# A GRU scan with its output layer: one PSUM bank for each gate, fewer waits, and another order of TensorE's work

## The diff under test

- Each of r, z, n has a PSUM bank of its own (`ps_gates`, two sets of three banks). The hidden products come as r, then n, then z, each eight tiles of 64 columns.
- The three seeds become one instruction, placed after the tanh of the step before. r is written into the tile of inputs, and the scan that makes `n_pre` takes its factors from PSUM and its addends from SBUF (before, the other way round).
- VectorE waits on one joined semaphore for r and n, and on one for tanh and `addends`.
- The output product is two matmuls of 128 x 256 for four steps, in steps 0 and 1 of four, and has one bank in place of two; its seed and its read-out move.
- Start-up: whole-bank flag products, biases spread from one row, four products of zeros (`keep_warm`), the load of h0 moved to the other DMA queue behind `wi[0]`, and the load of the output weights waits for `wi[0]` in place of `wi[1]`.
- TensorE's loop is three steps, three rounds of eight, five steps; the others keep theirs.

```diff
-            act.dma_start(bias_rows[::B, :], ...)
-            act.dma_start(h_init[:, :], h0).then_inc(s_h0, 16)
+            act.dma_start(bias_row[:, :], ...)
...
+            def seed(s):
+                act.activation(ps_sums[s % 2], inputs[:, s % 2, 1:, :, 1], ACT.Copy).then_inc(s_seed, 1)
...
-                if seeds:
-                    act.wait_ge(s_inputs, t + 2)
-                    seed_z(s + 1)
-                    seed_r(s + 1)
-                act.wait_ge(s_rh, t + 1)
-                act.activation(r[:, :, 1], ps_rh[s % 2][:, 2 * BW::2], ACT.Sigmoid).then_inc(s_r, 1)
-                if seeds:
-                    seed_n(s + 1)
+                act.wait_ge(s_rp, t + 1)
+                act.activation(inputs[:, s % 2, 0, :, 0], ps_r[s % 2], ACT.Sigmoid).then_inc(s_rn, 1)
                 act.wait_ge(s_zp, t + 1)
                 act.activation(factors[:, :, 1], ps_z[s % 2], ACT.Sigmoid, scale=-1.0).then_inc(s_u, 1)
                 for c in range(HALVES):
                     act.wait_ge(s_npre, HALVES * t + c + 1)
-                    act.activation(addends[...], n_pre[...], ACT.Tanh).then_inc(s_n, 1)
+                    act.activation(addends[...], n_pre[...], ACT.Tanh).then_inc(s_addends[c], 1)
+                if not peeled(t, T - 1):
+                    act.wait_ge(s_inputs, t + 2)
+                    seed(s + 1)
...
-                    done = tiles(ps_rh[s % 2][:, ::2], hT[:, c, s % RING, :], wh[:, c], 0, 2 * BW)
-                done.then_inc(s_rh, 1)
+                    done = tiles(ps_r[s % 2], old[:, c], wh[:, c], BW, 2 * BW)
+                done.then_inc(s_rp, 1)
+                for c in range(HALVES):
+                    done = tiles(ps_n[s % 2], old[:, c], wh[:, c], 0, BW)
+                done.then_inc(s_rn, 1)
...
+                return pe.matmul(ps_y, hT[:, c, slot * GROUP:(slot + 1) * GROUP, :].rearrange("p t b -> p (t b)"),
+                                 wt[:, c, :], start=False, stop=True, skip_group_check=True)
...
-                dve.wait_ge(s_r, t + 1)
+                dve.wait_ge(s_rn, 2 * (t + 1))
...
-                    dve.wait_ge(s_n, HALVES * t + c + 1)
-                    if c == 0:
-                        dve.wait_ge(s_kept, t + 1)
+                    dve.wait_ge(s_addends[c], (2 - c) * (t + 1))
...
+            for _ in range(WARM):            # WARM = 3
+                keep_warm()                  # a product of zeros, 128 x 256
             input_product(0, 0, 0)
...
-            for t in range(RING):
+            for t in range(FLAG_STEP + 1):
                 step(t, t, 0)
-            with pe.Fori(1, LOOPS + 1) as i:
+            with pe.Fori(0, ROUNDS) as i:
```

More of the change, by code:

```diff
@@ L46 @@
 LAST = GROUPS - 1
-FLAG_STEPS = 0, 2
+BANK = 512
+FLAG_STEP = 2
 SIDES = 3
 PREPARE = 2
+ROUNDS = (T - FLAG_STEP - 1) // RING
+BIASES = 2 * GATES * BW
+WARM = 3
+BIAS_BANK = 1, 1
 def gru_projection_kernel(nc, xT, x_rows, h0, w_ih, w_hh, w_hz, gate_biases, w_out, b_out, y_rows):
@@ L55, in sb, with pb @@
             return ctx.enter_context(nc.sbuf_tensor(name, shape, F32))
-        def pb(name, width):
-            return ctx.enter_context(nc.psum_tensor(name, [P, 512], F32))[:, 0:width]
+        def pb(name, banks=1):
+            return ctx.enter_context(nc.psum_tensor(name, [P, banks * BANK], F32))
         def sem(name):
@@ L85, in gru_projection_kernel @@
         states = sb("states", [P, BW, 2])
+        hT_init = sb("hT_init", [P, HALVES, B])
         hT = sb("hT", [P, HALVES, RING, B])
-        bias_rows = sb("bias_rows", [P, 2 * GATES * BW])
+        bias_row = ctx.enter_context(nc.sbuf_tensor("bias_row", [1, BLOCKS * BIASES], F32))
         biases = sb("biases", [P, 2, GATES, BW])
         gate_bias = sb("gate_bias", [P, GATES, BW])
-        inputs = sb("inputs", [P, 2, GATES, BW, 2])
+        inputs = sb("inputs", [P, 2, GATES + 1, BW, 2])
         out_bias = sb("out_bias", [P, D])
@@ L102, in gru_projection_kernel @@
         table = sb("table", [P, 1])
[L105 to L110, removed]
+        ps_all = [pb(f"ps_gates{i}", GATES).rearrange("p (g w) -> p g w", g=GATES) for i in range(2)]
+        ps_gates = [g[:, :, 0:2 * BW] for g in ps_all]
+        ps_sums = [g[:, :, 1::2] for g in ps_gates]
+        ps_r, ps_z, ps_n = ([g[:, k, :] for g in ps_sums] for k in range(GATES))
+        ps_biases = ps_all[BIAS_BANK[0]][:, BIAS_BANK[1], 2 * BW:]
+        ps_in = pb("ps_in")[:, 0:GATES * BW]
+        ps_y = pb("ps_y")[:, 0:D]
         s_x = [sem(f"s_x{i}") for i in range(2)]
@@ L131, in gru_projection_kernel @@
         s_inputs = sem("s_inputs")
-        s_seedz = sem("s_seedz")
-        s_seedrh = sem("s_seedrh")
+        s_seed = sem("s_seed")
         s_yseed = sem("s_yseed")
-        s_rh = sem("s_rh")
+        s_rp = sem("s_rp")
         s_zp = sem("s_zp")
-        s_r = sem("s_r")
+        s_rn = sem("s_rn")
         s_u = sem("s_u")
-        s_n = sem("s_n")
-        s_kept = sem("s_kept")
+        s_addends = [sem(f"s_addends{c}") for c in range(HALVES)]
         s_npre = sem("s_npre")
@@ L160, in input_bank @@
         def input_bank(t):
-            return ps_once[:, 0:GATES * BW] if peeled(t, 1) else ps_in
+            return ps_y[:, 0:GATES * BW] if peeled(t, 1) else ps_in
         @block.sync
@@ L180, in _ @@
             sp.dma_start(wi[:, 0].rearrange("p j n -> p (j n)"), w_ih[:, 0, :]).then_inc(s_wi[0], 16)
+            sp.dma_start(h_init[:, :], h0).then_inc(s_h0, 16)
             sp.dma_start(wh[:, 0].rearrange("p j n -> p (j n)"), w_hh[:, 0, :]).then_inc(s_wh[0], 16)
-            sp.wait_ge(s_wi[1], 16)
+            sp.wait_ge(s_wi[0], 16)
             sp.dma_start(wt[:, :, :], w_out).then_inc(s_wo, 16)
@@ L227, in _, with seed_y, step @@
             act.activation(table[:, :], zeros[:, 0:1], ACT.Sigmoid)
[L230 to L253, removed]
-                if seeds:
-                    act.wait_ge(s_inputs, t + 2)
-                    if not known_below(t, 1):
-                        act.wait_ge(s_u, t)
-                    seed_z(s + 1)
-                    seed_r(s + 1)
-                act.wait_ge(s_rh, t + 1)
-                act.activation(r[:, :, 1], ps_rh[s % 2][:, 2 * BW::2], ACT.Sigmoid).then_inc(s_r, 1)
-                if seeds:
-                    seed_n(s + 1)
+            def seed(s):
+                act.activation(ps_sums[s % 2], inputs[:, s % 2, 1:, :, 1], ACT.Copy).then_inc(s_seed, 1)
+            def seed_y():
+                act.activation(ps_y, out_bias[:, :], ACT.Copy).then_inc(s_yseed, 1)
+            def step(t, s, rounds):
+                act.wait_ge(s_rp, t + 1)
+                act.activation(inputs[:, s % 2, 0, :, 0], ps_r[s % 2], ACT.Sigmoid).then_inc(s_rn, 1)
                 act.wait_ge(s_zp, t + 1)
@@ L268, in step @@
                     act.activation(addends[:, c * HW:(c + 1) * HW, 0], n_pre[:, c * HW:(c + 1) * HW, 1],
-                                   ACT.Tanh).then_inc(s_n, 1)
+                                   ACT.Tanh).then_inc(s_addends[c], 1)
+                if not peeled(t, T - 1):
+                    act.wait_ge(s_inputs, t + 2)
+                    if not known_below(t, 1):
+                        act.wait_ge(s_u, t)
+                    seed(s + 1)
                 if known_below(t, 1):
@@ L273, in step @@
                     act.activation(w_abs[:, :, :], wt[:, :, :], ACT.Abs, accum_out=abs_sum[:, :]).then_inc(s_abs, 1)
-            act.wait_ge(s_flags, 4)
+                if peeled(t, FLAG_STEP + 1):
+                    act.wait_ge(s_obias, 16)
+                    act.wait_ge(s_flags, 7)
+                    seed_y()
+                elif s % GROUP == 2 and not known_below(t, GROUP):
+                    act.wait_ge(s_y, 2 * rounds + s // GROUP)
+                    seed_y()
+            act.wait_ge(s_flags, 6)
             act.wait_ge(s_inputs, 1)
-            seed_r(0)
-            seed_n(0)
-            seed_z(0)
+            seed(0)
             for t in range(RING):
-                step(t, t)
+                step(t, t, 0)
             with act.Fori(1, LOOPS + 1) as i:
                 for k in range(RING):
-                    step(RING * i + k, k)
+                    step(RING * i + k, k, i)
             for t in range(T - RING, T):
-                step(t, t % RING)
+                step(t, t % RING, t // RING)
         @block.tensor
@@ L309, in hidden_product @@
             def hidden_product(t, s):
+                old = hT_init[:, :, :] if known_below(t, 1) else hT[:, :, (s - 1) % RING, :]
                 for c in range(HALVES):
@@ L318, in hidden_product, with project @@
+                done.then_inc(s_rn, 1)
                 if known_below(t, 1):
                     pe.wait_ge(s_wz, 16)
-                pe.wait_ge(s_seedz, t + 1)
                 for c in range(HALVES):
-                    done = tiles(ps_z[s % 2], hT[:, c, s % RING, :], wh_z[:, c], 0, BW)
+                    done = tiles(ps_z[s % 2], old[:, c], wh_z[:, c], 0, BW)
                 done.then_inc(s_zp, 1)
```

(98 more changed lines are left out.)

16 lines of the change are left out of this document (7 added, 9 removed).

## What the kernel has to compute

```python
def cell(h, x):                      # 32 steps, one after the other
    gi = x @ W_ih + b_ih
    gh = h @ W_hh + b_hh
    i_r, i_z, i_n = jnp.split(gi, 3, axis=-1)
    h_r, h_z, h_n = jnp.split(gh, 3, axis=-1)
    r = jax.nn.sigmoid(i_r + h_r)
    z = jax.nn.sigmoid(i_z + h_z)
    n = jnp.tanh(i_n + r * h_n)
    return (1.0 - z) * n + z * h
...
scale = jnp.mean(jnp.abs(weight))
w_t = jnp.clip(jnp.round(weight / (scale + EPS)), -1.0, 1.0)
x + einsum('bsi,oi->bso', hidden_states, w_t * scale) + bias
```

## Where the time went without the edit

| | us |
|---|---|
| time, median of 3 runs (lowest, highest) | 89.48 (89.29, 89.54) |
| profiled execution, its own time | 89.63 |
| its span | 87.6 |
| busy: TensorE / VectorE / ScalarE | 63.7 / 58.8 / 45.9 |
| a step in the middle: from `ps_rh`'s first product (49.47) to the next (51.79) | 2.32 |
| a step near the end (77.35 to 79.64) | 2.29 |
| the first hidden product starts (end of the start-up) | 8.90 |
| the granted TensorE clock in all stretches | 1.00 |

### One profiled run, no edit

How to read it: one execution, slowest core, us unless ns; L and a number is a source line. 1 busy time by engine, 2 the same in 40 slices (tenths; PEclk the granted TensorE clock), 3 DMA queues, 4 the chain that set the end, 5 groups by cost and what they waited for, 6 DMA issues and landing times.

```text
span 87.6 us, 4682 instructions
## 1 busy us (share of the span) xinstructions
PE 63.7 (73%) x1866; PEld 46.0 (52%) x1866; DVE 58.8 (67%) x288; ACT 45.9 (52%) x236; POOL 0.2 (0%) x4
## 2 busy tenths in 40 slices
PE   4998978766677777777766777777677777777540
PEld 3314766444555555666645555555566666664520
DVE  2025469989877686668566877777666866786770
ACT  0231685564556655755356555655575555655410
POOL 0000000000000000000000000000000000000000
PEclk9999999999999999999999999999999999999999
DMA  1997502200140022200310023001300120002112
GB/s 32 229 402 225 138 18 56 71 4 11 35 114 8 0 64 64 67 0 6 125 60 0 0 86 94 0 0 60 120 0 7 54 73 4 7 0 73 54 60 60
DMA packets 4995, 5.43 MB, mean 62 GB/s; under 512 B 1040, under 2 KB 4212, under 8 KB 4980
## 3 DMA queue, kind: packets, MB, share of 16 engines
q1 hardware_dynamic: 4396, 4.26, 16.6%
q10 hardware_dynamic: 584, 0.96, 2.9%
HBM read 4.17 MB, written 1.05 MB: 60 GB/s over the span
## 4 chain that ended last, share of the span: by engine, by line
DVE 55%; ACT 17%; issue 11%; PE 6%; DMA 5%; ACTq 2%; DVEq 1%
DVE n_pre L435 15%; DVE states L447 15%; DVE inputs L417 12%; ACT ps_z L231 6%; DVE addends L439 6%; ACT r L261 6%; DMA wi<-w_ih 5%; ACT ps_rh L234 4%; DVE hT L450 3%; PE ps_rh L293 3%; PE ps_once L293 2%; ACTq L220 1%; DVE w_delta L476 1%; PE ps_in L293 1%; DVE wt L479 1%
## 5 line engine op out<-in xcount | busy, mean ns | idle before, releaser
L293 PE MATMUL ps_rh<-wh,hT 128*32 128x128 f32 x512 | 21.0, 283 | 18.9 <-DVE hT L450 18.9
L293 PE MATMUL ps_in<-wi,x_in 128*32 128x192 f32 x496 | 26.8, 333 | 0.3 <-DMA wi<-w_ih 0.3
L293 PEld LDWEIGHTS ps_rh<-wh,hT 128*32 128x32 f32 x512 | 12.3, 109 | 27.9 <-DVE hT L450 25.6
L435 DVE TENSOR_TENSOR_SCAN n_pre<-r,ps_rh 128x64 f32<-128x64 f32 x64 | 14.9, 274 | 15.4 <-ACT r L261 15.4
L231 ACT ACTIVATE ps_z<-inputs 128x64 f32<-128x64 f32 x32 | 7.5, 235 | 27.9 <-DVE inputs L417 27.9
L447 DVE TENSOR_TENSOR_SCAN states<-factors,addends 128x64 f32<-128x64 f32 x64 | 15.2, 279 | 3.3
L293 PEld LDWEIGHTS ps_in<-wi,x_in 128*32 128x32 f32 x496 | 13.8, 111 | 4.3 <-issue 1.2
L268 ACT ACTIVATE addends<-n_pre 128x32 f32<-128x32 f32 x64 | 13.1, 234 | 1.8 <-DVE n_pre L435 0.3
L293 PE MATMUL ps_z<-wh_z,hT 128*32 128x64 f32 x512 | 13.0, 219 | 0.0
L330 PE MATMUL ps_y<-wt,hT 128*32 128x128 f32 x248 | 12.2, 273 | 0.0
L293 PEld LDWEIGHTS ps_z<-wh_z,hT 128*32 128x32 f32 x512 | 11.3, 111 | 0.0
(11 more groups left out here) (42 smaller groups left out, 23.1 us busy)
## 6 DMA issues: line engine op xcount, KB each, us to landing
x_in<-xT SPq DMA_DIRECT2D x8, 128.0 KB, 2.5
x_res<-x_rows SPq DMA_DIRECT2D x8, 128.0 KB, 2.1
y_rows<-y SPq DMA_DIRECT2D x7, 128.0 KB
wi<-w_ih SPq DMA_DIRECT2D x1, 384.0 KB, 3.9
wi<-w_ih ACTq DMA_DIRECT2D x1, 384.0 KB, 4.6
wh<-w_hh SPq DMA_DIRECT2D x1, 256.0 KB, 4.1
wh<-w_hh ACTq DMA_DIRECT2D x1, 256.0 KB, 4.8
wh_z<-w_hz ACTq DMA_DIRECT2D x1, 256.0 KB, 4.9
```

What stands on the lines that cost most here:

```text
L293: done = pe.matmul(bank[j * B:(j + 1) * B, :], stationary, w[:, j, c0:c1], start=start, stop=stop, tile_position=(0, j * B), skip_group_ch ...
L435: dve.tensor_tensor_scan(*(a[:, half, :].rearrange("p e k -> p (e k)") for a in (n_pre, r)), ps_rh[s % 2][:, c * BW:(c + 1) * BW], 0.0, AL ...
```

## On the chip

Run time went down by 5.9%.

The changed kernel took 84.89 us (median of 4 runs, 83.67 to 85.95), the kernel before 89.46 us beside it (89.29 to 89.54). The ratio is 0.941, 95% interval 0.932 to 0.949.

A forecast was written before the change was run, and what follows sets the result against it. The prediction took a ring of 32 dependent steps, 2.32 us each in the middle, to bound the kernel. 27 steps times 0.19 give 5.1 us, four early steps nothing, start-up near even: 84.4 us, between 82.9 and 86.6.

The forecast's parts named there:

- r's early product: Front of each step: r's own 64-column product, first in line, signals at 0.53 instead of 0.76; n_pre about 0.79, 0.22 earlier.
- n and z not late: TensorE's products after r's: n ends near 0.70, z still near 0.90, since the columns are the same in sum.
- The way to slower: TensorE held by weight loads: a third set ends z 0.35 later, addends 0.07 to 0.1 later, about 92 us; slower: chance 0.07.
- A step, 0.18 to 0.20 us less: Each middle step: n_pre 0.22 earlier, addends at 1.21 instead of 1.39, joined waits some hundredths; 0.18 to 0.2 gained.
- Room on TensorE: TensorE, busy 64 to 70% of the time, has room; the output product has no more columns than before.
- Four early steps gain nothing, 27 steps gain 0.19: Four early steps have VectorE full with output weights and gain nothing; 27 steps times 0.19 are 5.1 us.
- The start-up near even: Before the steps: one seed for three and an earlier load, against three products of zeros before the first input product; near even.
- the ring: The kernel's chain of 32 dependent steps, 2.32 us each in the middle; 27 of them were to gain 5.1 us.

## Afterwards

### Why the prediction was right, and where it was not

The main cause: in the changed kernel r's product is first and alone, so r's sigmoid starts 0.53 us after the product's start instead of 0.76, n_pre (the sum that goes into tanh) at 0.80 instead of 1.01, and a step takes 2.13 us instead of 2.32. With only n's product put ahead of r's again the step took 2.27 us and the kernel 88.1 us instead of 85.7 beside it. The joined wait of VectorE is the second part: with it split again on top of that the step took 2.34 us. A condition of both is that the seed, ScalarE's copy of the inputs into PSUM, is out of r's way: with it put ahead of r's sigmoid alone, that started at 0.74 and the looped steps took 2.23.

- r's early product. The forecast was: r's signal at 0.53 and n_pre at 0.79, by the 0.47 of the same shape at the kernel's end. Measured were 0.53 and 0.80.
- n and z not late. The forecast was that the products take their time by the columns, so z would end near 0.90. It ended, by the trace, at 0.91, with forty-eight instructions where there had been thirty-two; that is 0.04 later than before (0.87), so the count cost a little. The way to slower, a third set of weight loads at 0.35 on the path, did not come about. It was also priced too low: by the forecast's own numbers the addends would have stood at 1.21 + 0.35 = 1.56, 0.17 later than the 1.39 before and not 0.07 to 0.1, and 31 such steps on 89.5 us would have given about 94.8 us and not 92. The Trainium skill, "Perfetto Trace Analysis", section "Summary: the profiler window per engine type", says that TensorE's shown end is an estimate. The trace bears the shown end out here: ScalarE's sigmoid of z, which can't start before z is done, starts at 0.98.
- A step, 0.18 to 0.20 us less. It was 0.19. The forecast had 0.22 at n_pre, 0.18 at the addends because these wait for z's sigmoid, and some hundredths from joined waits. Measured were 0.21 at n_pre and 0.15 at the addends (1.24 instead of 1.39, where 1.21 was forecast). The gap from the addends' end to the scan shrank from 0.10 to 0.04; as the addends themselves took 0.23 instead of 0.20, 0.03 of it was left. The last 0.01 came behind the scan. So the joined wait carries more of the gain than the forecast's words suggest.
- Room on TensorE. The forecast read TensorE as busy for 64 to 70% of the time. Between 20 and 60 us of the trace before it was busy for 29.63 of 40 us, 74%, and in the changed kernel for 83% of the span. In steps with a part of the output product it had no gap left ahead of the next hidden product, which still started 0.23 to 0.24 after the start of the transpose, as before (0.24).
- Four early steps gain nothing, 27 steps gain 0.19. The four steps with output-weight work (n_pre of step 1 to that of step 5) went from 22.20 - 12.52 = 9.68 us to 23.53 - 14.26 = 9.27, so they gained 0.41. The other 27 gained 63.00 - 57.76 = 5.24, where 5.1 was forecast. But 0.49 of the 5.24 are two long steps in the trace before (2.69 and 2.44 us instead of 2.32), which no part of the forecast foresaw; without them the 27 gained 0.18 each.
- The start-up near even. This step failed in the profiled execution. The first n_pre came 1.89 us later (12.12 against 10.23). Three products of zeros, 128x256 each, were put ahead of the first input product; they took 2.93 us there, and the weights that the input product needs landed at about 6.0, as the first of them began, so the input product started at 8.77 instead of 5.77. The forecast had set one seed for three and an earlier load against them, without a figure for the products. Without these three products the kernel took 82.8 us instead of 85.7, with a ratio of 0.925 (0.918 to 0.932) against 0.950 (0.938 to 0.962), and had its first n_pre at 9.30, with the same steps. The 2.75 us between 12.05 and 9.30 hold both the three products and the earlier change to the fast pace in that execution; at the fast pace the three took 1.56 in another run. In the two traces with the three products at the fast pace the first n_pre stood at 9.75 and 9.82, ahead of the 10.23 of the kernel before, whose trace was at the slow pace. What the start-up costs thus hangs on the pace, which the forecast did not reckon with.

The total was forecast at 84.4 and came to 84.89 us. The steps gave 0.5 us more than was forecast, in part by the two long steps before, and the start-up took 1.9 more in the profiled execution and less in others. These misses have opposite signs. That the ring would give some 5 us was forecast for the right reason; that the median came within 0.5 us of the forecast is in part luck. A second set of four runs had its median at 85.71.

### What to carry to other kernels

In a ring of dependent steps, give the product that starts the longest chain a place of its own at the front, even if that makes more instructions (what the bank of its own was worth was not measured apart): here it brought the sigmoid forward by 0.23 us a step, with the same columns and the other products ending 0.04 to 0.05 later. Keep other work of the next engine out of its way too (here the seed). Then look at once for the second path behind it (here z's sigmoid and the addends), for it cuts the gain: 0.22 us earlier at n_pre was worth 0.14 a step. Joining two waits of the engine in the ring was worth 0.07 us a step, half as much as the reordering; and work that is meant to bring an engine up to pace belongs only where the engine would be idle: here three such products stood ahead of an input product whose weights had landed, and the kernel was 2.9 us faster by the medians without them.

### What the runs showed of the hardware

- TensorE has two paces in the start-up, and the moment of the change varies between executions with the same work before it. Eight instructions of 1x384 at 4.5 us took 1.50 us in three traces with the changed start-up beside the first (n_pre first at 12.05, 12.48 and 12.49), and 1.01, 1.04 and 1.19 in the three others (9.30, 9.82 and 9.75). All these kernels had run the same products until then. In the slow ones the pace rose only at about 10 us; the kernel before was slow until about 9.5 us in its trace. The first n_pre differs by 2.2 to 2.7 us between the traces at the slow pace and those at the fast one with the same start-up, as much as the 2.3 us over which the changed kernel's runs spread. That it is this which spreads them fits, but its own two traces are both at the slow pace. The Trainium skill, "TensorE: Matmul & The Clock Gate", section "What's actually happening", gives two clocks, 1.2 GHz by default and 2.4 GHz once activity has released the gate. The traces agree with a factor near two (2.93 and 1.56 us for the same six instructions), but the granted clock in them does not show the lower level.
- The granted clock reads 1.00, the level of 2.4 GHz, in these stretches at either pace: at 5.9 to 8.8 us of the changed kernel with the slow pace, and at 10.7 to 12.2 with the fast one. In a start-up the duration of a known shape has to be read beside it.
- One more wait of VectorE ahead of the scan of the state put its start 0.10 instead of 0.03 us after the end of the addends, in two kernels that differ in this alone.
- With its loop of eight steps put back, TensorE stood once for 0.77 us with nothing but "issue" named, shortly ahead of the first turn of its loop, and not at the second. What it waited for stays open.
